# Other places for the shared blocks between the experts, one batch of raw chunks, and a later load of expert 4

**Trace summary.** How to read it: one execution, slowest core, us unless ns; L and a number is a source line. 1 busy time by engine, 2 the same in 40 slices (tenths; PEclk the granted TensorE clock), 3 DMA queues, 4 the chain that set the end, 5 groups by cost and what they waited for, 6 DMA issues and landing times.

```text
span 1056.8 us, 25166 instructions
## 1 busy us (share of the span) xinstructions
PE 870.9 (82%) x9543; PEld 528.2 (50%) x9544; DVE 560.2 (53%) x1223; ACT 222.1 (21%) x569; POOL 356.5 (34%) x388
## 2 busy tenths in 40 slices
PE   0276766767676676899999999999998989999978
PEld 0154555545454454665454644645445436454455
DVE  6799999999999998755211111111111211111216
ACT  1332313222222311411121111111210211112100
POOL 6455362726355500013322332232322322332120
PEclk9999999899999999989999999999998999999989
DMA  8976575758575654767999999999999999999827
GB/s 240 338 258 211 190 247 203 257 177 266 167 273 203 212 201 162 262 252 265 386 389 393 390 383 401 387 393 388 391 392 403 392 387 403 395 388 395 326 101 275
DMA packets 69229, 320.74 MB, mean 303 GB/s; under 512 B 12864, under 2 KB 13017, under 8 KB 48204
## 3 DMA queue, kind: packets, MB, share of 16 engines
q1 hardware_dynamic: 47215, 261.20, 64.3%
q0 software_dynamic: 21248, 56.55, 16.7%
q10 hardware_dynamic: 605, 0.72, 0.2%
HBM read 308.55 MB, written 12.93 MB: 304 GB/s over the span
## 4 chain that ended last, share of the span: by engine, by line
PE 56%; DVE 20%; issue 11%; DVEq 8%; DMA 5%; POOL 0%; ACT 0%; SPq 0%; ACTq 0%; POOLq 0%
PE ps L1351 21%; DVE big L650 14%; PE ps L1410 10%; PE ps L957 7%; DVEq L641 4%; PE ps L1285 3%; PE ps L669 3%; DVEq L648 3%; PE ps L984 3%; DMA big<-in_L_ffn_Wu 3%; PE ps L1383 2%; PE ps L1344 2%; PE ps L702 1%; PE ps L1404 1%; DMA big<-xn_d,big 1%
## 5 line engine op out<-in xcount | busy, mean ns | idle before, releaser
L650 DVE TENSOR_TENSOR big<-big 128x640 f32 (+1 forms) x512 | 372.8, 801 | 5.9 <-DMA big<-xn_d,big 3.1
L669 PE MATMUL ps<-big,mixed 128*32 128x128 f32 x5024 | 177.3, 287 | 136.5 <-DVE big L650 136.5
L1351 PE MATMUL ps<-big 128*64 128x512 f32 x1024 | 242.3, 616 | 11.5 <-issue 7.6
L669 PEld LDWEIGHTS ps<-big,mixed 128*32 128x32 f32 x5024 | 140.8, 114 | 188.5 <-DVE big L650 158.9
L367 POOL DMA_INDIRECT big<-xn_d,big x147 | 167.9, 1142 | 164.1 <-PE ps L669 122.2
L1242 POOL DMA_INDIRECT big<-h_d,big x64 | 62.9, 982 | 365.8 <-issue 270.2
L1361 DVE TENSOR_TENSOR mixed<-big,ps 128x256 f32<-128x256 f32 x64 | 27.0, 421 | 266.9 <-ACT big L1358 266.7
L1351 PEld LDWEIGHTS ps<-big 128*64 128x64 f32 x1024 | 69.8, 140 | 139.8 <-issue 136.5
L1410 PE MATMUL ps<-big,mixed 128*64 128x256 f32 x1024 | 124.6, 385 | 0.4 <-issue 0.3
L1311 POOL DMA_INDIRECT y_d<-big x74 | 75.5, 1020 | 126.9 <-DVE big L1423 94.2
L1410 PEld LDWEIGHTS ps<-big,mixed 128*64 128x64 f32 x1024 | 67.9, 136 | 34.8 <-issue 3.6
(11 more groups left out here) (226 smaller groups left out, 665.3 us busy)
## 6 DMA issues: line engine op xcount, KB each, us to landing
big<-in_L_ffn_Wg SPq DMA_DIRECT2D x64, 1024.0 KB, 19.0
big<-in_L_ffn_Wu SPq DMA_DIRECT2D x64, 1024.0 KB, 23.8
big<-in_L_ffn_Wd SPq DMA_DIRECT2D x64, 1024.0 KB, 21.3
big<-in_edge_attr SPq DMA_DIRECT2D x31, 1280.0 KB, 6.9
big<-y_d SPq DMA_DIRECT2D x10, 768.0 KB, 10.7
big<-xn_d,big POOLq DMA_INDIRECT x147
big<-in_L_ffn_sWg SPq DMA_DIRECT2D x2, 1024.0 KB, 6.3
big<-in_L_ffn_sWu SPq DMA_DIRECT2D x2, 1024.0 KB, 8.4
```

Source lines behind the costliest of these rows:

```text
L650: ins = dve.tensor_tensor(pr[k % 2][:, 0:chunks, EXT * p:EXT * (p + 1)], xs[s][:, 0:chunks, ds(o1, EXT)], es[s][:, 0:chunks, ds(o2, EXT)], ...
L669: ins = pe.matmul(edge_bank(k // SPQ)[WIN * h:WIN * (h + 1), h0:h0 + HP * EXT], onehot[s][:, CW * h + r, :], pr[k % 2][:, CW * h + r, :], ...
L1351: ins = pe.matmul(bank(k2)[TA * h:TA * (h + 1), :].rearrange("p (w f) -> p w f", w=2), xgT[k2][:, k, 0:TA], gu[:, :, k, W * h:W * (h + 1)] ...
```

**Timings so far.**

| What | Value |
|---|---|
| Median of three runs | 1055.34 us (1051.6 to 1056.99) |
| Profiled execution | 1058.04 us, span 1056.8 us |
| TensorE (PE) busy | 870.9 us, 82% |
| VectorE (DVE) busy | 560.2 us, 53% |
| DMA from 520 to 700 us | 391 GB/s, engines' share 1.02 |
| DMA from 460 to 480 us | 72 to 223 GB/s in slices of 5 us |
| Last expert's matmuls end | 1018.1 us |
| Reads of y_d in the tail | ten of 768 KB, the first issued at 1024.0 us |

**Task.**

```python
x = x + gnn(layernorm(x), edge_attr, path_coeffs, src, dst, path_indices)
x = x + ffn(layernorm(x))

def gnn(nodes, edges, coeffs, src, dst, paths):       # 16 segments of 32, 64 paths
    x1 = nodes[src].reshape(-1, 16, 32); x2 = edges.reshape(-1, 16, 32)
    i1, i2, i3 = paths[:, 0], paths[:, 1], paths[:, 2]
    contrib = coeffs[None, :, None] * x1[:, i1, :] * x2[:, i2, :]
    edge_out = zeros.at[:, i3, :].add(contrib)
    return zeros.at[dst].add(edge_out)

def ffn(x):                                           # D = F = 512
    shared = sum(silu(x @ sWg[e]) * (x @ sWu[e]) @ sWd[e] for e in range(2))
    top_w, top_i = top_k(softmax(x @ Wr), 6); gate = top_w / sum(top_w), placed by top_i
    routed = sum(silu(x @ Wg[e]) * (x @ Wu[e]) @ Wd[e] * gate[:, e:e+1] for e in range(64))
    return shared + routed + x
```

**Patch.** The eight shared blocks 1 to 8 now get places of their own between the experts: the up parts behind the down product of experts 6, 13, 20, 27, 36, 42, 48, 54, and the down parts behind experts 10, 17, 24, 31, 40, 46, 52, 58. Before, there were seven (up: 6, 14, 22, 30, 38, 46, 54; down: 10, 18, 26, 34, 42, 50, 58). Only block 9 is left in the tail, where VectorE now sums blocks 0 to 3 alone. The second shared expert's weights are loaded behind those of expert 35, not 38. Expert 4's weights wait for the gather of expert 3's rows. At the start two quarters of the first edges are loaded at once, not one, and the ten raw chunks are normalised in one batch, five by ScalarE and five by VectorE.

```diff
-    load_edges(0, 0, quarters=range(1))
+    load_edges(0, 0, quarters=range(2))
...
-    x_raw = [sem(f"x_raw{k}") for k in (0, 1)]
-    RAW_A = RAW - 3
+    x_raw = sem("x_raw")
+    RAW_ACT = RAW // 2
...
-    load_edges(0, 0, quarters=range(1, QW), short=True)
+    load_edges(0, 0, quarters=range(2, QW), short=True)
...
-    normalise_raw(0, RAW_A)
-    normalise_raw(RAW_A, RAW)
+    dve.wait_ge(x_raw, 16 * RAW)
+    for c in range(RAW):
+        V(dve.bn_stats(raw6[:, c, :], xs[0][:, c, :]))
+    V.own()
+    for c in range(RAW):
+        V(dve.bn_aggr(rawmv[:, c, :], raw6[:, c, :]))
+    V.own()
+    inverse_std(rawmv[:, :, 1], rawst[:, 0, :], rawst[:, 1, :], rawst[:, 2, :], rawst[:, 3, :])
+    V(dve.scalar_tensor_tensor(rawst[:, 4, :], rawmv[:, :, 0], -1.0, rawst[:, 2, :], ALU.mult, ALU.mult))
+    after(act, V)
+    for c in range(RAW_ACT):
+        A(act.activation(xs[0][:, c, :], xs[0][:, c, :], ACT.Identity, scale=rawst[:, 2, c:c + 1],
+                         bias=rawst[:, 4, c:c + 1]))
+    for c in range(RAW_ACT, RAW):
+        V(dve.tensor_scalar(xs[0][:, c, :], xs[0][:, c, :], rawmv[:, c, 0:1], rawst[:, 2, c:c + 1],
+                            ALU.subtract, ALU.mult))
...
     load_expert(3, 3)
-    load_expert(4, 4)
...
-    UPS = 8
+    UP_AT = {6: 1, 13: 2, 20: 3, 27: 4, 36: 5, 42: 6, 48: 7, 54: 8}
+    DOWN_AT = {10: 1, 17: 2, 24: 3, 31: 4, 40: 5, 46: 6, 52: 7, 58: 8}
...
+    sync.wait_ge(g_in[3], 16)
+    load_expert(4, 4)
     for t in range(NS, E):
...
-        if t == 38:
+        if t == 35:
             sync.wait_ge(de_ok, NB + 1)
             shw.append(load_shared(1, *shared))
...
     def add_down(b, o):
 
-        dve.wait_ge(three_ok, b - (NB - 3))
+        dve.wait_ge(three_ok, b - (NB - 2))
...
-    shared_up(8, BEG, BEU)
-    shared_hidden(8, BEG, BEU)
-    sum_rows(0)
-    finish(0)
-    shared_up(9, 0, 1, lag=0)
-    shared_down(8, BH, stop=False)
-    sum_rows(1)
+    shared_up(9, 0, 1)
     shared_hidden(9, 0, 1)
     shared_down(9, BC, stop=False)
-    three_rows(3, BH)
     three_rows(4, BC)
-    finish(1)
-    sum_rows(2)
-    finish(2)
-    sum_three(3)
-    add_down(3, BH)
+    for b in range(NB - 1):
+        sum_rows(b)
+        finish(b)
     sum_three(4)
     add_down(4, BC)
```

More of the change, by code:

```diff
@@ L527, in gnn_moe @@
                                 bass.IndirectOffsetOnAxis(ap=idx[:, c:c + 1], axis=0)
-                                ).then_inc(x_raw[c >= RAW_A], 16)
+                                ).then_inc(x_raw, 16)
     sync.wait_ge(V.sem, ln1[BA_ - 1])
@@ L1449, in first_items, with quad @@
         transpose_hidden(4 * i, 0)
-    def quad(i, left, at_=None, up=None, dn=None):
+    def quad(i, left, at_=None):
         for s in range(4):
@@ L1482, in quad @@
                 shared_add(0, BEG)
[L1483 to L1488, removed]
+            if at(t, *UP_AT):
+                shared_up(UP_AT[t], BEG, BEU)
+                shared_hidden(UP_AT[t], BEG, BEU)
+            if at(t, *DOWN_AT):
+                shared_down(DOWN_AT[t], BEG)
+                shared_add(DOWN_AT[t], BEG)
             if s + 1 < left:
@@ L1512, in gnn_moe @@
     for i in range(QF):
-        quad(i, min(10, E - 4 * i), up=(i + 1) // 2 if i % 2 == 1 and (i + 1) // 2 < UPS else None,
-             dn=i // 2 if i % 2 == 0 and 0 < i // 2 < UPS else None)
+        quad(i, min(10, E - 4 * i))
     for eng in (sync, act, pool, pe, dve):
```

**Predicted.** From 520 us to the last expert TensorE was taken as hardly ever idle and the DMA engines as full. The terms 3 - 7.5 - 2.5 - 1.5 = -8.5 us gave about 1046.8 us, range 1039 to 1055.

**After the run.** The edit saved 1.2% of the run time.

| What | Before | Changed |
|---|---|---|
| Median | 1055.34 us (7 runs) | 1043.51 us (7 runs, 1041.3 to 1048.59) |
| Ratio of the times | 1 | 0.9884, 95% interval 0.9866 to 0.9902 |
| Span of the profiled execution | 1056.8 us | 1042.4 us |
| First product on VectorE starts | 43.8 us | 41.2 us |
| First gather of an expert's rows issued | 449.6 us | 444.4 us |

The kernel became 1.16% faster, about 12.2 us by the ratio (interval 10.3 to 14.2 us). The two profiled executions lie 14.4 us apart, a little more than the medians. Reading down the table, 2.6 us of them are won before the first product and another 2.6 us before the first gather; 6.9 us between the first gather and the first down product; nothing over the whole expert stage (541.6 and 541.5 us from the first down product's start to the last one's end), although it now holds one more shared block; and 2.2 us in the tail.

A forecast was written before the change was run, and what follows sets the result against it.

The forecast's parts named there:

- the first gather: Ahead of the experts: expert 4's weights no longer share the DMA engines with the first gather, 2.5 us off.
- 3 us charged for the extra block: Expert stage: 3 us added for what stays unfilled, as the second shared weights enter full queues three experts sooner.
- 7.5 us from the tail: Tail: with one block, reading the routed rows becomes the limit, 31 us against 38.7 us, 7.5 us less.
- the two terms of the blocks: Tail with one block, 7.5 us less; expert stage with one more block, 3 us more.
- the moved 3 MB would cost nothing later: From 460 to 480 us the DMA engines are half idle, so expert 4's moved weights cost nothing there.
- The rival of the forecast: Expert stage: weights' stream pushed back 8 us, extra block (11 us) fills no wait, about 1067 us; slower was given 0.06.
- half of it would give 1056 us: Expert stage: a milder case, half of the weights' stream pushed back and the block filling no wait, 1056 us.
- The step that waits of 10.9 us could take up most of 11.0 us of work: Expert stage: a shared block's 11.0 us, put earlier, can fill most of TensorE's 10.9 us of waits.
- The step that failed: Tail: two blocks' up products took 15.9 us in a row; with one block, the routed rows' reading limits instead.
- the forecast's 31 us: Tail: last rows land about 26 us after the last expert, then vector operations and the store add some 5 us.
- an even 390 GB/s: Tail: 7.7 MB of routed rows read from 1024.0 us at about 390 GB/s, some 20 us.
- The start: At the start: fewer edges compete with the gathers, against a later normalising batch and possibly later source indices, 1.5 us off.

**Why the prediction was right, and which of its steps were not.**

The forecast was 1046.8 us, from a sum of -8.5 us, with a range of 1039 to 1055 us; measured were 1043.51 us, by the ratio 12.2 us faster. The direction and the range held. The split did not: of the four terms three were mis-sized by much. Two erred to one side (the first gather, 2.5 us where 6.3 were measured, and 3 us charged for the extra block, which cost none), one to the other (7.5 us from the tail, where the traces show 2.2), and they partly cancel. That the two terms of the blocks, -7.5 and +3 us, add up to 4.5 us and the blocks alone measured 4.3 us is luck.

**The main cause: expert 4's weights no longer hold up the first gather (forecast 2.5 us, measured 6.3 us).** With only this part changed the kernel took 1050.33 us, ratio 0.9940 (0.9922 to 0.9958); with only this part undone in the changed kernel 1050.72 us, ratio 0.9943 against 0.9884, that is 6.2 us lost. More than half of the kernel's gain is here.
**That the moved 3 MB would cost nothing later was right.** The DMA engines had room between 460 and 480 us: 128 GB/s on average, and 17 to 223 GB/s in slices of 5 us (the table before the change says 72 to 223; its last slice is 17). With the weights moved and nothing else the stretch from the first down product's start to the last one's end took 541.3 us, against 541.6. The rival of the forecast, a stream of weights set back by 8 us, did not come. Its "half of it would give 1056 us" does not come out of its own terms either: half of 8 and 11 us, less the 7.5 us, gives 1057.3 us.

**The eighth block between the experts (forecast 3 us of cost, in the two traces none).** The step that waits of 10.9 us could take up most of 11.0 us of work was right. The stretch took 541.6 us before and 541.5 us after. TensorE's waits at the gate and up products fell by 6.5 us, to 4.4, and the gate and up products' own busy time by 8.5 us over the kernel (242.3 to 233.8 us), 2.9 of them at the first expert. The remaining 5.6 us fit fewer products at half clock behind such waits, which the forecast had no term for. The new places for the other seven blocks win nothing by themselves: with them alone the ratio was 0.9994 (0.9983 to 1.0005). Why it fits was shown with 10.6 us of matmuls of no use put into the kernel before: behind expert 24 the stretch took 542.0 us, behind expert 60, past the last wait, 551.4 us. So in this kernel the stream of the weights sets the length of the stage, and TensorE's work was free where waits still lay ahead of it.

**The tail (forecast 7.5 us, in the traces 2.2 us).** The chain now goes through the reads of the routed rows, as forecast. The step that failed is that taking one block's products off TensorE would shorten the tail: a tail of two blocks is as short once a pause in it is gone, as told below. Two sizes of the forecast's 31 us were off. The last rows were there 29.5 us after the last down product, not 26: the first block's rows took 8 us from the first read's issue at 1011.5 us to VectorE's first sum at 1019.6 us, where an even 390 GB/s had been assumed from the first moment. And the three-row sum on TensorE, behind 11 us of idle time, took 5.5 us. With TensorE kept busy the sum took 2.8 us and the tail of the profiled execution 34.9 us in place of 36.5, but the kernel's ratio was 0.9881 against 0.9884, so that no gain is clear of the uncertainty of 1.9 us to either side.

Nor are the reads the only limit. From 1019.6 to 1035.4 us VectorE was busy without a break with the sums of blocks 0 to 3, and it waited only 0.31 us for the last rows. The forecast had no term for these 15.9 us, which begin when the first block's rows land.

**What the forecast had not seen at all: where an instruction stands.** The tail of the kernel before has a pause of 2.78 us in the middle of a run of matmuls, after five of them, with nothing to wait for. Ten tiny matmuls added some 590 us earlier removed it and made the kernel before 2.4 us faster (ratio 0.9977, 0.9962 to 0.9991), with a tail of 34.7 us. All four profiled kernels with two blocks in the tail and the pause took 38.7 to 39.6 us there, all four without it 34.7 to 35.6 us, and the tails of one block with nothing else changed in them 35.3 to 36.5 us. So a tail of one block is no shorter than an undisturbed one of two. By that the blocks' part, 4.3 us when changed alone, owes an estimated 2.4 us to the pause that the new tail happens not to have; no run put the pause into the new tail. The other 2 us are within the two runs' intervals. That the pause is a late fetch of instructions fits the traces but is not shown: it goes with the position, and a 16 KB transfer of an instruction queue starts in the pause or within 0.15 us of its start in all four kernels that have it, but the trace does not say for which engine, and no run changed the fetch. The Trainium skill, "Runtime: NRT & Kernel Launch", section "Instruction fetch mechanics", says that instructions are fetched in sequential blocks, that crossing a block is mostly hidden, and that a taken branch out of the fetched ones is not. Here the pause comes shortly behind the branch over the code for overfull experts, and is not hidden, while TensorE hardly waits between 480 and 1018 us, where the trace has 63 such transfers.

**The start (forecast 1.5 us, measured 1.2 us alone, 2.2 us by undoing it).** The term held within the uncertainty, which for the part alone reaches just past zero. The first product came 2.6 to 3.0 us earlier.

The three parts, each changed alone, give 6.3 + 1.2 + 4.3 = 11.8 us of the 12.2 us measured.

**What to carry to other kernels.**

Where the granted clock falls behind a pause of TensorE, price the pause by what runs at half clock behind it as well as by its own length, and look for large prefetches that travel beside a small transfer on the critical path. In this stage, which streams weights at the full DMA rate, work was free only ahead of the last wait for weights, so put it there and read the waits by time, not only in total. Before a gain of two or three microseconds is put down to an edit, shift the instructions by a few harmless ones: in this kernel that alone moved the time by 2.4 us.

**What the runs showed of the hardware that was not expected.**

- A pause of 2.2 to 2.8 us within a run of independent matmuls came and went with the number of TensorE instructions ahead of it. It was there in all four profiled kernels with the old tail and the old count, and in none of the four with 20 or more instructions added. Another pause of 2.2 to 2.8 us ahead of the tail's first up product was there in all of them, and in those with the new tail.
- TensorE idle for 2.57 us was enough here for a granted clock of 0.50 from 455 to 465 us; the same sixteen matmuls took 6.58 us in place of 3.65. In the kernel with the ten tiny matmuls a pause of 2.49 us left the granted clock at 1.00 in all of the next 10 us.
- Ten reads of 768 KB, which move at up to 440 GB/s once under way, delivered the first block's rows only 8 us after the first was issued, and the last about 24 us after.
